# Matrices merged in halves, and neighbours along s by transfers that shift y by a partition

**Trace summary.** The page is one execution under the profiler, slowest core; times in us unless marked ns, Lnnn a source line. Parts: engine busy times, 40 slices in busy tenths (PEclk is TensorE's granted clock), DMA queues, the critical chain, the costliest instruction groups (busy, mean ns, idle before and its releaser), DMA issues. The chain is left out here.

```text
span 79.6 us, 2108 instructions
## 1 busy us (share of the span) xinstructions
PE 74.8 (94%) x650; PEld 70.4 (89%) x650; DVE 48.9 (61%) x139; ACT 39.2 (49%) x77; POOL 7.2 (9%) x16
## 2 busy tenths in 40 slices
PE   4999979998989999999999999999999999999970
PEld 4955778998979999999999999999999999989950
DVE  0009993940282876379449736882999665788580
ACT  0606095640087239714971496359836464662500
POOL 5505650600000000000000000000000000000000
PEclk9999999999999999999999999999999999999999
DMA  1998849796785685567566954466383101010312
GB/s 20 329 275 260 325 176 357 279 319 234 256 324 224 222 309 222 227 219 272 207 247 206 349 224 183 158 238 259 138 263 135 71 21 45 16 58 0 99 33 66
DMA packets 9516, 15.64 MB, mean 197 GB/s; under 512 B 1187, under 2 KB 2467, under 8 KB 9507
## 3 DMA queue, kind: packets, MB, share of 16 engines
q1 hardware_dynamic: 9072, 15.08, 53.1%
q10 hardware_dynamic: 434, 0.44, 1.9%
HBM read 6.08 MB, written 2.10 MB: 103 GB/s over the span
## 5 line engine op out<-in xcount | busy, mean ns | idle before, releaser
L569 PE MATMUL bank<-xT,w_slot 128*128 128x128 f32 x256 | 33.9, 277 | 0.7 <-DVE w_slot L350 0.5
L576 PE MATMUL bank<-w,hT 128*128 x256 | 33.7, 276 | 0.2 <-ACT hT L330 0.2
L569 PEld LDWEIGHTS bank<-xT,w_slot 128*128 128x128 f32 x256 | 31.6, 192 | 2.0 <-issue 1.2
L576 PEld LDWEIGHTS bank<-w,hT 128*128 128x128 f32 x256 | 31.0, 192 | 0.6 <-issue 0.6
L330 ACT ACTIVATE hT<-bank 128x512 f32<-128x512 f32 x32 | 19.0, 594 | 15.1 <-PE bank L569 14.7
L315 ACT ACTIVATE q<-y,lin,neg_zr 128x128 f32<-128x128 f32 x31 | 14.0, 485 | 4.0 <-DVE y L398 4.0
L398 DVE TENSOR_TENSOR y<-bank,x_sb 128x512 f32<-128x512 f32 (+2 forms) x13 | 6.3, 486 | 10.1 <-PE bank L576 10.1
L419 DVE TENSOR_TENSOR point<-q,y 128x512 f32<-128x512 f32 (+2 forms) x12 | 6.0, 499 | 8.7 <-ACT q L315 8.6
L440 DVE SCALAR_TENSOR_TENSOR res<-bank,z_sb,local 128x128 f32<-128x128 f32 x31 | 9.0, 344 | 1.3 <-DVE local L427 0.5
L427 DVE SCALAR_TENSOR_TENSOR local<-side,z_sb,point 128x128 f32<-128x128 f32 x31 | 9.2, 346 | 0.8
L307 ACT ACTIVATE y_hi<-y 128x512 fp32r<-128x512 f32 x5 | 3.2, 631 | 9.2 <-DVE y L398 9.2
(11 more groups left out here) (40 smaller groups left out, 29.0 us busy)
## 6 DMA issues: line engine op xcount, KB each, us to landing
w_slot<-w SPq DMA_DIRECT2D x28, 256.0 KB, 2.4
xT<-in_xt SPq DMA_DIRECT2D x8, 256.0 KB, 3.9
x_sb<-in_xs SPq DMA_DIRECT2D x8, 256.0 KB, 3.2
out<-res SPq DMA_DIRECT2D x5, 256.0 KB, 2.7
a_sb<-in_a SPq DMA_DIRECT2D x2, 256.0 KB, 4.7
out<-res SPq DMA_DIRECT2D x4, 128.0 KB, 1.8
b_sb<-in_b SPq DMA_DIRECT2D x1, 256.0 KB, 3.1
b_sb<-in_b ACTq DMA_DIRECT2D x1, 256.0 KB, 4.0
```

What stands on the lines that cost most here:

```text
L569: last = nc.tensor.matmul(h_bank[b % 2][:, c * S:(c + 1) * S], w1_slot[:, b % NS, c * P:(c + 1) * P], xT[:, b], start=True, stop=True)
L576: last = nc.tensor.matmul(acc, hT[:, b % NH, c], w2[:, bass.ds(e, 1), c * D:(c + 1) * D].rearrange("p a d -> p (a d)"), start=(c == 0), st ...
```

**Timings so far.**

| what | value |
|---|---|
| time, median of 3 runs | 81.61 us (81.53 to 81.87) |
| the profiled execution's own time, and its span | 81.41 us, 79.6 us |
| TensorE (PE) busy | 74.8 us, 94% of the span |
| VectorE (DVE) busy | 48.9 us, 61% |
| ScalarE (ACT) busy | 39.2 us, 49% |
| DMA, mean | 197 GB/s, 15.64 MB |

**Task.**

```python
def lora(x, ids, Wa, Wb):                      # ALPHA = 2.0, rank 16 common and 16 per expert
    low = einsum('bsd,brd->bsr', x, Wa[ids])
    return ALPHA * einsum('bsr,bor->bso', low, Wb[ids])

h = x @ wi.T + ALPHA * common_i(x) + lora(x, ids, experts_wi_a, experts_wi_b)   # 128 -> 512
h = relu(h)
o = h @ wo.T + ALPHA * common_o(h) + lora(h, ids, experts_wo_a, experts_wo_b)   # 512 -> 128
y = x + o                                      # [32 rows b, 128 s, 128 d], float32
lap_x = y[.., d-1] - 2 y + y[.., d+1]          # along d, reflected at the ends
lap_y = y[s-1, ..] - 2 y + y[s+1, ..]          # along s, reflected at the ends
out = y + zX[b] * lap_x + zY[b] * lap_y + zR[b] * y * (1 - y)
```

**Modification.** w1 is merged in halves of 256 columns for experts 0 to 3 (left halves in banks 4 to 7), whole for 4 to 7; the sum of expert 6 is made on TensorE, by a product of wi with a scaled unit matrix, and copied by ScalarE. One warm-up product in front and six behind the merges go. In four-row units the two float32r products, ScalarE's rounding and VectorE's remainder go; ScalarE's queue issues four transfers within SBUF (y shifted up, y shifted down, and two of the reflected edge rows), VectorE adds the two shifted copies, and the -2 zY y goes into the bias of q. The q of row 0 stands ahead of the relu. Unit 0 begins one row later. TensorE reads the experts' numbers earlier. For the smaller units the band product stays.

```diff
-WARMUPS = 7
+WARMUPS = 6
...
-BEGIN = [rows.stop + 1 for rows in UNITS]
+BEGIN = [max(rows.stop + 1, LEAD + 2) for rows in UNITS]
...
-LAP_AT = {4: 2, 2: 1, 1: 0}
-
-Q_AHEAD = {4: {}, 2: {0: (0,)}, 1: {0: (0,)}}
-Q_BEHIND = {4: {0: (0, 1), 1: (2, 3)}, 2: {0: (1,)}, 1: {}}
-
-W1_ADDED = (0, 1, 2, 4, 5, 6)
-W1_SCALED = (3, 7)
+
+LAP_AT = {2: 1, 1: 0}
+SHIFTED = [u for u in range(NU) if SIZE[u] == GROUP]
+
+Q_AHEAD = {4: {0: (0,)}, 2: {0: (0,)}, 1: {0: (0,)}}
+Q_BEHIND = {4: {0: (1, 2), 1: (3,)}, 2: {0: (1,)}, 1: {}}
+
+
+
+W1_ADDS, W1_SUMS = 8, 4
...
+        LEFT, RIGHT, WHOLE = slice(0, F // 2), slice(F // 2, F), slice(0, F)
+
+        def m1_bank(m, columns):
+
+            return bank[J + m] if columns == LEFT and m < J else bank[m]
...
-            for n, m in enumerate(W1_SCALED):
+            for n, (m, columns) in enumerate([(3, LEFT), (3, RIGHT), (7, LEFT), (7, RIGHT)]):
                 pool.wait_ge(w1_scaled, n + 1)
-                nc.gpsimd.tensor_tensor(w1[:, m], w1[:, m], wi_sb[:], ALU.add).then_inc(w1_finished, 1)
+                nc.gpsimd.tensor_tensor(w1[:, m, columns], w1[:, m, columns], wi_sb[:, columns],
+                                        ALU.add).then_inc(w1_finished, 1)
...
-            def scale_w1(n):
-                act.wait_ge(m1_ready, W1_SCALED[n] + 1)
-                nc.scalar.activation(w1[:, W1_SCALED[n]], bank[W1_SCALED[n]][:, :], ACT.Copy,
-                                     scale=ALPHA).then_inc(w1_scaled, 1)
+            def scale_w1(m, columns, m1_count, made):
+                act.wait_ge(m1_ready, m1_count)
+                nc.scalar.activation(w1[:, m, columns], m1_bank(m, columns)[:, columns], ACT.Copy,
+                                     scale=ALPHA).then_inc(made, 1)
 
             def scale_w2(n, m2_count, from_bank):
                 act.wait_ge(m2_ready, m2_count)
                 nc.scalar.activation(w2[:, W2_SCALED[n]], from_bank[:, :], ACT.Copy,
                                      scale=ALPHA).then_inc(w2_scaled, 1)
 
-            scale_w1(0)
-            act.wait_ge(lap_made, 6)
-            nc.scalar.activation(lap_r[:], lap_t[:], ACT.Copy).then_inc(lap_rounded, 1)
+            scale_w1(3, LEFT, 4, w1_scaled)
+            scale_w1(3, RIGHT, 8, w1_scaled)
             act.wait_ge(ld_itok, 16)
             first_experts = [expert_of(1), expert_of(2)]
-            scale_w1(1)
+            scale_w1(7, LEFT, 10, w1_scaled)
+            scale_w1(7, RIGHT, 10, w1_scaled)
+            scale_w1(6, WHOLE, 12, w1_copied)
             scale_w2(0, 4, bank[3])
-            act.wait_ge(w1_added, len(W1_ADDED))
-            act.wait_ge(w1_finished, len(W1_SCALED))
+            act.wait_ge(w1_added, W1_ADDS)
+            act.wait_ge(w1_finished, W1_SUMS)
+            act.wait_ge(w1_copied, 1)
...
-            def round_y(u):
-                act.wait_ge(y_done, u + 1)
-                nc.scalar.activation(y_hi[:, u % NB, 0:SIZE[u]], y[:, u % NB, 0:SIZE[u]],
-                                     ACT.Copy).then_inc(y_hi_done, 1)
...
+                linear = lin_far if u in SHIFTED else lin
                 act.wait_ge(y_done, u + 1)
                 for n in rows:
                     b = UNITS[u].start + n
                     last = nc.scalar.activation(q[:, u % NB, n], y[:, u % NB, n], ACT.Identity,
-                                                bias=lin[:, b:b + 1], scale=neg_zr[:, b:b + 1])
+                                                bias=linear[:, b:b + 1], scale=neg_zr[:, b:b + 1])
...
+            def shift_up(u):
+                k, rows = u % 2, y[:, u % NB, 0:GROUP].rearrange("p j d -> p (j d)")
+                act.wait_ge(y_done, u + 1)
+                if u >= 2:
+                    act.wait_ge(far_done, u - 1)
+                up = near[:, k, 0].rearrange("p j d -> p (j d)")
+                nc.scalar.dma_start(up[1:P - 1], rows[0:P - 2]).then_inc(near_in[k], 16)
+
+            def shift_down(u):
+                k, rows = u % 2, y[:, u % NB, 0:GROUP].rearrange("p j d -> p (j d)")
+                down = near[:, k, 1].rearrange("p j d -> p (j d)")
+                nc.scalar.dma_start(down[1:P - 1], rows[2:P]).then_inc(near_in[k], 16)
+
+            def reflect(u):
+
+                k, rows = u % 2, y[:, u % NB, 0:GROUP].rearrange("p j d -> p (j d)")
+                for n in range(2):
+                    nc.scalar.dma_start(near[0:P:P - 1, k, n].rearrange("p j d -> p (j d)"),
+                                        rows[1:P - 1:P - 3]).then_inc(near_in[k], 16)
+
             for t in range(B + 1):
+                for u in SHIFTED:
+                    if BEGIN[u] == t:
+                        shift_up(u)
                 for u in range(NU):
-                    if BEGIN[u] == t and not exact(u):
-                        round_y(u)
                     if t - BEGIN[u] in Q_AHEAD[SIZE[u]]:
                         factor_rows(u, Q_AHEAD[SIZE[u]][t - BEGIN[u]])
...
-                    act.wait_ge(coef, 3)
+                    act.wait_ge(coef, 4)
+                for u in SHIFTED:
+                    if BEGIN[u] == t:
+                        shift_down(u)
+                    if BEGIN[u] + 1 == t:
+                        reflect(u)
...
+            def add_w1(m, columns, m1_count):
+                dve.wait_ge(m1_ready, m1_count)
+                nc.vector.scalar_tensor_tensor(out=w1[:, m, columns], in0=m1_bank(m, columns)[:, columns],
+                                               scalar=ALPHA, in1=wi_sb[:, columns], op0=ALU.mult,
+                                               op1=ALU.add).then_inc(w1_added, 1)
+
             dve.wait_ge(ld_wi, 16)
-            for m in W1_ADDED:
-                if m == J:
-                    dve.wait_ge(ld_itok, 16)
-                    first_experts = [expert_of(0), expert_of(3)]
-                dve.wait_ge(m1_ready, m + 1)
-                nc.vector.scalar_tensor_tensor(out=w1[:, m], in0=bank[m][:, :], scalar=ALPHA, in1=wi_sb[:],
-                                               op0=ALU.mult, op1=ALU.add).then_inc(w1_added, 1)
-            dve.wait_ge(w1_added, len(W1_ADDED))
-            dve.wait_ge(w1_finished, len(W1_SCALED))
+            for m in range(3):
+                add_w1(m, LEFT, m + 1)
+            for m in range(3):
+                add_w1(m, RIGHT, J + m + 1)
+            dve.wait_ge(ld_itok, 16)
+            first_experts = [expert_of(0), expert_of(3)]
+            add_w1(4, WHOLE, 9)
+            add_w1(5, WHOLE, 11)
+            dve.wait_ge(w1_added, W1_ADDS)
+            dve.wait_ge(w1_finished, W1_SUMS)
+            dve.wait_ge(w1_copied, 1)
...
+            nc.vector.scalar_tensor_tensor(out=lin_far[:], in0=z_sb[:, 1], scalar=-2.0, in1=lin[:],
+                                           op0=ALU.mult, op1=ALU.add).then_inc(coef, 1)
...
-            def y_rest(u):
-                k, n = u % NB, SIZE[u]
-                dve.wait_ge(y_hi_done, split_units(u))
-                nc.vector.tensor_tensor(y_lo[:, k, 0:n], y[:, k, 0:n], y_hi[:, k, 0:n].bitcast(F32),
-                                        ALU.subtract).then_inc(y_lo_done, 1)
+            def add_near(u):
+                dve.wait_ge(near_in[u % 2], 64 * (u // 2 + 1))
+                nc.vector.tensor_tensor(far[:, u % 2], near[:, u % 2, 0], near[:, u % 2, 1],
+                                        ALU.add).then_inc(far_done, 1)
...
-                dve.wait_ge(lap_ready, u + 1)
+                if u in SHIFTED:
+                    dve.wait_ge(far_done, u + 1)
+                else:
+                    dve.wait_ge(lap_ready, u - len(SHIFTED) + 1)
                 dve.wait_ge(local_done, u + 1)
                 if u >= NR:
                     dve.wait_ge(stored[u % NR], 16 * (u // NR))
                 for n in range(SIZE[u]):
                     b = UNITS[u].start + n
-                    last = nc.vector.scalar_tensor_tensor(out=res[:, u % NR, n],
-                                                          in0=lap_bank[u % NO][:, n * D:(n + 1) * D],
+                    along_s = far[:, u % 2, n] if u in SHIFTED else lap_bank[u % NO][:, n * D:(n + 1) * D]
...
             for u in range(4):
                 add_x(u)
                 neighbours(u)
-                y_rest(u)
                 points(u)
                 local_terms(u)
+                add_near(u)
                 finish(u)
...
             add_x(4)
             neighbours(4)
-            y_rest(4)
             add_x(5)
             neighbours(5)
             points(4)
             local_terms(4)
+            add_near(4)
             finish(4)
...
+                return nc.tensor.matmul(m1_bank(m, columns)[:, columns], a1_sb[rows, q_], b1_sb[rows, q_, columns],
+                                        start=True, stop=(m != 6))
...
             pe.wait_ge(ld_a1, 16)
-            for q_ in range(Q):
-                pe.wait_ge(ld_b1[q_], 16)
-                for j in range(J):
-                    merge_w1(q_ * J + j)
-            for n in range(1, 4):
```

(97 more changed lines are left out.)

**Predicted.** TensorE, busy 94% of the span, bounds the kernel before; a loop through VectorE and ScalarE was to take over. Periods +2.8, unit 4 -0.5, expert loads and later unit 0 -0.3, front -0.5: +1.5, so 83.1 us, range 80.0 to 86.2.

**Effect.** New time over old: 1.107, so slower.

The changed kernel takes 90.47 us (median of 4 runs, 89.74 to 90.84), against 81.57 us (81.53 to 81.87) for the kernel before beside it: 1.107 times the time, 95% interval 1.0998 to 1.1141. It is slower by 8.9 us. The profiled execution took 90.84 us, its span is 88.8 us.

What follows compares the result with a forecast made beforehand.

Steps and rivals of the forecast that it cites:

- The loop takes over from TensorE: Units: with the two products gone TensorE would want 7.1 us, but a loop of VectorE and ScalarE sets a longer period.
- The loop without the cost of transfers is 7.9 us: Four-row units: y, q, point, local, new sum and res add to 7.7 us, with gaps 7.9, against 7.6 before.
- The issues cost 0.3 to 0.6 us in a period: ScalarE, four-row units: four transfer issues, two of them and q of row 3 behind a relu, add 0.3 to 0.6 us.
- A late landing of the reflected rows can add to it.: Loop of the four-row units: late arrival of the reflected rows can lengthen the period; no size given.
- Sum of the periods: +2.8 us for four: Four-row units: a period of 8.3 us, 0.7 worse in each of four periods, +2.8 us.
- The front gives 0.5 and the earlier loads of experts' numbers and the later first unit 0.3 us: Front: w1 chain started earlier by halves, one matrix off VectorE, 0.5 us; hoisted expert loads and later unit 0, perhaps 0.3.
- Unit 4 keeps its 0.5 us: Unit 4: the saving of about 0.5 us from the two dropped TensorE products remains.
- The other side: the issues cost nothing, 80.2 us: Issues run beside ScalarE's activations, loop stays 7.6 us, front, unit 4 and some period gains remain: 80.2 us; faster given 0.27.

**Why the prediction was wrong.**

The direction was right, and the loop that was to take over from TensorE did. But one piece of that loop, the landing of the transfers, had no term in the sum, and others were mis-sized: 83.1 us forecast with 86.2 as the upper end, 90.47 measured.

The main cause of the 8.9 us is a loop through three engines, in which the new transfers stand. VectorE makes y, ScalarE issues transfers and makes q and the relu, VectorE makes point, local, the sum of the transferred neighbours and the result, and only then the next y; TensorE waits for the relu. With the sum and the result placed behind the next y, and nothing else altered, the kernel took 83.02 us instead of 90.47; with the transfers left out and the order kept it took 79.9.

Point by point:

- *The loop takes over from TensorE.* Right. The period from y to y went from 7.50 to 7.75 us to 8.91 to 9.94 us, and TensorE stood still for 3.3 us in the second unit.
- *The loop without the cost of transfers is 7.9 us.* Too long for three of the four periods. With the transfers left out they were 7.09, 7.32 and 7.19 us, and the kernel took 79.9 us against 81.78 for before; only the first was 8.22, where before had 7.50, so some of what the first unit lost isn't due to transfers. I had kept the 3.4 us from the end of y to point, although the rounding of 0.63 us goes from that stretch and only one q instead of two stands behind the second relu; measured from the start of y, it fell from 4.07 to 3.36 us.
- *The issues cost 0.3 to 0.6 us in a period.* Too small by half or more. They were priced by the first loads, up to 0.54 us; a shift over 126 partitions took 0.80 to 0.85 us, up to 1.47 in the first unit, and an edge transfer 0.6. They lengthen the way from y to point by 1.13 us in the second unit (4.49 less 3.36). Over the kernel, from the first y to the third y of the two-row units, twenty transfers with 64 bytes in a partition made it 45.96 us against 41.14 with none: 4.8 us for issues. In most units this error and the one before it cancel: from the end of y to point I had 3.7 to 4.0 us with issues, and the changed kernel shows 3.81 in the second unit, 3.87 and 3.82 in the next two. In the first it was 5.29, as two of its issues took 1.47 and 1.18 us.
- *"A late landing of the reflected rows can add to it."* This is the step that failed: named, but given no term in the sum. It was worth 3.9 us in waits before the five sums (up to 1.5 us each), over half of the 7.4 us that the forecast missed. In the same stretch the changed kernel took 50.15 us, with 64 bytes in a partition 45.96, and with full rows issued but not awaited 46.18: 4.0 to 4.2 us for the landing. That last kernel took 85.5 us as a whole. Which of the four transfers landed last the traces don't say.
- *Sum of the periods: +2.8 us for four.* Measured +7.5 (37.99 less 30.47). Of the missing 4.7, the waits for the landing ahead of these four sums are 3.6 (0.23, 1.12, 1.54 and 0.69), and the rest is the first unit: less its wait it took 9.7 us against the 8.3 forecast, where the other three took 8.2 to 8.3.
- *The front gives 0.5 and the earlier loads of experts' numbers and the later first unit 0.3 us.* Not seen. The first y started 0.1 to 0.3 us earlier in four traces and 1.6 later in two, and with the old front put back the changed kernel took 90.31 us instead of 90.47, which is no difference beyond the spread of its runs (89.74 to 90.84). The 0.3 us for the earlier reading of the experts' numbers and the later first unit were tested by no run of their own.
- *Unit 4 keeps its 0.5 us.* It didn't: from its y to the third y of the two-row units the time grew by 0.54 us (11.62 to 12.16), with a wait of 0.33 for the landing in it.
- *The other side: the issues cost nothing, 80.2 us.* They did cost; 80.2 is close to what the kernel took without any transfers, 79.9.

What else moves suggests why the landing is late. In the changed kernel the next four slots' copies (256 KB each) are issued from 34.25 us, in SyncE's order right behind the store of the unit before (33.16), which waits for its result:

```profile
33.16 0.35 SPq L216 DMA_DIRECT2D out<-res  x1
...
33.76 0.83 ACTq L327 DMA_DIRECT2D near<-y  x1
...
34.25 4.88 SPq L207 DMA_DIRECT2D w_slot<-w  x4
```

That is in the same microseconds as the four transfers (33.76 to 36.96). The result that lets the next y be made thus also lets the burst begin, and the median time from issue to landing of such a copy rose from 2.4 to 3.6 us; with 64 bytes in a partition it was 2.7. No run moved the copies away from the transfers, so that the burst delays the landing is argued and not shown; shown is that the wait goes with the bytes. The Trainium skill, page "DMA: Bandwidth & Descriptors", section "Issuing engines are not separate DMA queues", says that transfers started by different engines run on the same 16 DMA engines and interleave; by that rule, the trace agrees, since cutting the bytes of one queue shortened the landing of the other's.

The first issue of the first unit took 1.47 us, while SyncE was issuing slot copies at 0.49 us each (22.84 to 27.28). The Trainium skill, page "Perfetto Trace Analysis", section "DMA Instruction — HWDGE (DVE, Sync)", has the generator of descriptors locked for exclusive use within an issue's reported time, so that the waiting for the lock counts in it. The 1.47 against 0.83 us agrees with that, but the last three issues of the second unit, inside SyncE's next burst (34.25 to 39.13), took 0.80, 0.63 and 0.58 us, no longer than elsewhere, and no run here isolates it.

What stays open: what makes up the 1.2 us by which the kernel is still above before when sum and result stand behind the next y. Its periods grow from 7.35 to 8.67 us, and nothing was run to explain the growth.

**What to carry to other kernels.**

When an engine's work in program order closes a loop with others, price every piece of the loop in order, the issues of transfers on the issuing engine and their landing too: each can stand in the period in full, even when each of these engines has time to spare (here VectorE 55% and ScalarE 42% busy). Take the price of an issue from a transfer of the same shape, and look whether the event that starts a transfer also releases another queue's burst. If a result has no reader but a store, put it behind the work that others wait for: moving it here, with the sum of the transferred neighbours and so the wait for them, was worth 7.4 us, 90.47 to 83.02.

**What the runs showed of the hardware.**

An issue's length on ScalarE's queue didn't depend on the bytes: 850 and 847 ns at the median for 2,048 and 64 bytes in each of 126 partitions, and 624 and 623 ns for two partitions. To issue a slot's copy over 128 partitions took SyncE 493 ns.

The same front can run at two paces. In four of six traces of kernels with the new front the two products that add wi for expert 6 take this (ns: least, median, most; here the kernel with sum and result behind the next y):

```profile
L603 PE MATMUL bank<-wi_sb,half_eye x2: 593/645/697, 7.4 to 8.0; 128*128 128x512 f32 x2
```

and in the other two this (here the changed kernel):

```profile
L600 PE MATMUL bank<-wi_sb,half_eye x2: 967/1094/1222, 8.7 to 9.7; 128*128 128x512 f32 x2
```

The granted clock in the windows view is 1.00 from 4.05 to 10.60 us in both, so that row doesn't tell them apart; the durations differ by 1.7 times, and the first y comes 1.7 to 1.9 us later. The windows view (window, its us, busy us and instructions of PE, PEld, DVE, ACT and POOL, granted clock, DMA share, GB/s) of the changed kernel, and then of the one with sum and result behind the next y:

```profile
8.70:10.60 1.90, 1.90 (x7) 0.49 (x6) 0.74 (x2) 0.16 (x1) 1.37 (x2) 1.00 0.30 113
```

```profile
8.70:10.60 1.90, 1.76 (x37) 1.60 (x38) 0.89 (x2) 1.02 (x3) 0.24 (x1) 1.00 0.51 194
```

In that stretch the first is still at the sum for expert 6, with 7 products, where the second is through the merges of w2, with 37. What sets the pace wasn't isolated: with a seventh warm-up product the one trace taken was a quick one, and so were three of the five with six.
